# A selective-scan recurrence kept in rows of (state, batch), with decays transposed ahead and four tokens read per group

**Profile.** How to read it: one execution, slowest core, us unless ns; L and a number is a source line. 1 busy time by engine, 2 the same in 40 slices (tenths; PEclk the granted TensorE clock), 3 DMA queues, 4 the chain that set the end, 5 groups by cost and what they waited for, 6 DMA issues and landing times. The chain is left out here.

```text
span 5109.9 us, 89796 instructions
## 1 busy us (share of the span) xinstructions
PE 4056.3 (79%) x33676; PEld 2499.5 (49%) x33676; DVE 2293.9 (45%) x4413; ACT 1910.4 (37%) x3553; POOL 859.5 (17%) x868
## 2 busy tenths in 40 slices
PE   5996478589929994999975986499999984996298
PEld 3553345245514442555542433388888862553143
DVE  3664632344443323555642335355555443564332
ACT  2443012223314442433442447355555522443044
POOL 1110057111003442221201320000000001110032
PEclk8997689778959996999986997555555557997599
DMA  2220053121110002222201002400000011220100
GB/s 77 57 60 4 16 154 41 29 67 49 39 31 11 0 0 38 51 40 40 46 7 31 0 3 86 57 1 1 1 1 1 1 52 48 64 58 10 36 0 17
DMA packets 203478, 169.32 MB, mean 33 GB/s; under 512 B 93570, under 2 KB 178180, under 8 KB 198564
## 3 DMA queue, kind: packets, MB, share of 16 engines
q1 hardware_dynamic: 191860, 155.27, 12.3%
q0 software_dynamic: 11264, 8.92, 1.3%
HBM read 106.93 MB, written 52.46 MB: 31 GB/s over the span
## 5 line engine op out<-in xcount | busy, mean ns | idle before, releaser
L1537 PEld LDWEIGHTS ssm_y_ps<-ssm_c_blk,ssm_turned_sb 128*128 128x128 f32 x2048 | 468.3, 334 | 0.0
L601 ACT ACTIVATE att_prob<-att_slot 128x768 f32<-128x768 f32 (+1 forms) x384 | 283.6, 739 | 472.4 <-PE att_slot L494 320.3
L707 DVE TENSOR_REDUCE att_neg<-att_slot 128x6 f32<-128x768 f32 (+1 forms) x384 | 329.7, 861 | 245.2 <-PE att_slot L469 149.6
L1537 PE MATMUL ssm_y_ps<-ssm_c_blk,ssm_turned_sb 128*128 128x8 f32 x2048 | 438.9, 344 | 0.0
L2434 PE MATMUL e_out_ps<-e_hid,e_down_w 128*128 128x512 f32 x784 | 396.3, 595 | 2.0 <-POOL e_hid L2477 2.0
L1179 DVE TENSOR_REDUCE att_neg<-att_slot 128x6 f32<-128x768 f32 x256 | 244.7, 956 | 228.7 <-PE att_slot L975 225.0
L1100 ACT ACTIVATE att_prob<-att_slot 128x768 f32<-128x768 f32 x256 | 207.4, 810 | 330.6 <-PE att_slot L989 330.6
L1572 ACT ACTIVATE ssm_turned_sb<-ssm_turn_ps 128x512 f32<-128x512 f32 x256 | 152.9, 597 | 413.9 <-PE ssm_turn_ps L1525 413.9
L1515 PE MATMUL ssm_feed_ps<-ssm_b_blk,ssm_tok 32*128 32x256 f32 x1024 | 263.9, 670 | 49.3 <-DVE ssm_b_blk L1598 49.0
L2458 ACT ACTIVATE e_weight<-e_wb_ps 128x512 f32<-128x512 f32 x256 | 152.7, 597 | 397.0 <-PE e_wb_ps L2419 376.6
L1525 PE MATMUL ssm_turn_ps<-main_ident,ssm_states 128*128 128x128 f32 x1024 | 282.8, 432 | 9.4 <-DVE ssm_states L1623 9.4
(11 more groups left out here) (441 smaller groups left out, 7850.9 us busy)
## 6 DMA issues: line engine op xcount, KB each, us to landing
stack_rows<-att_parts SPq DMA_DIRECT2D x192, 96.0 KB, 2.3
att_qst<-stack_rows SPq DMA_DIRECT2D x96, 96.0 KB
att_kst<-stack_rows SPq DMA_DIRECT2D x96, 96.0 KB
att_qst<-stack_rows SPq DMA_DIRECT2D x96, 64.0 KB
att_kst<-stack_rows SPq DMA_DIRECT2D x96, 64.0 KB
e_gate_w<-in_m_gate_w SPq DMA_DIRECT2D x6, 1024.0 KB, 4.9
e_down_w<-in_m_down_w SPq DMA_DIRECT2D x6, 1024.0 KB, 9.4
diff_q<-att_parts SPq DMA_DIRECT2D x64, 96.0 KB, 2.1
```

The source lines that it names most:

```text
L601: act.activation(prob[(k // 2) % 2][:, 2 * (k % 2):2 * (k % 2) + 2, :], x[:, :, 0:SW], ACT.Exp, scale=SCALE).then_inc(sem("exped"), 1)
L707: dve.tensor_reduce(neg[:, 2 * k:2 * k + 2, :], x, AX.X, ALU.max, negate=True).then_inc(sem("maxed"), 1)
L1537: mm = pe.matmul(y_ps[t // W % 2][:, hf, t % W, g * B8:(g + 1) * B8], turned_sb[t % 2][:, GR * hf + g, :], c_blk[:, g * SEQ + t, :], start ...
```

**Starting point.**

- median of 3 runs: 5113.32 us (5103.67 to 5116.76)
- the profiled execution: 5111.76 us
- its span: 5109.9 us
- TensorE busy (matmuls): 4056.3 us, 79%
- VectorE busy: 2293.9 us, 45%
- ScalarE busy: 1910.4 us, 37%
- mean granted clock of TensorE: 0.79

**Computes.**

```python
def step(state, inp):                      # state: (16 sequences, 256 channels, 16 states)
    x_t, dt_t, B_t, C_t = inp
    dA = jnp.exp(jnp.clip(dt_t[:, :, None] * A[None], -10.0, 10.0))
    dB = dt_t[:, :, None] * B_t[:, None, :]
    state = jnp.clip(state * dA + x_t[:, :, None] * dB, -10.0, 10.0)
    y_t = jnp.einsum('bdn,bn->bd', state, C_t) + D * x_t
    return (state, y_t)
...
_, ys = jax.lax.scan(step, state0, (tm(x_in), tm(dt), tm(Bm), tm(Cm)))
```

**Change tried.** The state tile becomes (state, sequence) on the partitions, in two groups of eight sequences, and the 256 channels on the free axis. The feed exchanges its stationary and moving operands. The decays, still computed with channels on the partitions, are transposed by TensorE into PSUM ahead of their token, and VectorE reads them there. The states are no longer transposed or copied: C's diagonal of eight columns is the stationary operand and 256 columns of the state move, for four tokens at once, each into its own 32 rows of PSUM. ScalarE copies that result to SBUF, TensorE transposes it back, and ScalarE copies it to `y`, once per four tokens.

```diff
-        states = st.sb("states", [P, W, HF, L])
-        kept = st.sb("kept", [P, HF, L])
-        moved = st.sb("moved", [P, HF, L])
-        turned_sb = [st.sb(f"turned_sb{i}", [P, HF * GR, P]) for i in range(2)]
-        feed_ps = [st.ps(f"feed_ps{i}", [P, HF, L]) for i in range(4)]
-        turn_ps = [st.ps(f"turn_ps{i}", [P, HF * GR, P]) for i in range(2)]
-        y_ps = [st.ps(f"y_ps{i}", [P, HF, W, NBATCH]) for i in range(2)]
-        names = ("w_loaded a_done a_ready c_ready b_ready expd fed mult_done add_done stepped turned turn_copied "
-                 "read_out y_copied").split()
+        states = st.sb("states", [P, W, GR, D])
+        kept = st.sb("kept", [P, GR, D])
+        moved = st.sb("moved", [P, GR, D])
+        y_sb = st.sb("y_sb", [P, GR, D])
+        feed_ps = [st.ps(f"feed_ps{i}", [P, GR, D]) for i in range(4)]
+        decay_ps = [st.ps(f"decay_ps{i}", [P, GR, D]) for i in range(2)]
+        y_ps = st.ps("y_ps", [P, GR, D])
+        back_ps = st.ps("back_ps", [P, GR, HF, P])
...
-                for hf in range(HF):
-                    for n in range(2):
-                        p = t % 4 + n
+                for g in range(GR):
+                    for p in (t % 4, t % 4 + 1):
                         r = slice(32 * p, 32 * p + 32)
-                        mm = pe.matmul(feed_ps[p][:, hf, :], tok[r, v, hf * P:(hf + 1) * P],
-                                       b_blk[v % 2][r, 2 * h:2 * h + 2, :, :].rearrange("p g n b -> p (g n b)"), start=True, stop=True)
+                        mm = pe.matmul(feed_ps[p][:, g, :], b_blk[v % 2][r, 2 * h + g, :, :].rearrange("p n b -> p (n b)"),
+                                       tok[r, v, 0:D], start=True, stop=True)
                 mm.then_inc(sem("fed"), 1)
 
             def turn(t):
-                pe.wait_ge(sem("stepped"), t + 1)
+
+                if t % W == 0:
+                    pe.wait_ge(sem("expd"), 2 * (t // W) + 2)
                 if t >= 2:
-                    pe.wait_ge(sem("turn_copied"), t - 1)
-                for hf in range(HF):
-                    for g in range(GR):
-                        mm = pe.transpose(turn_ps[t % 2][:, GR * hf + g, :], states[:, t % W, hf, g * P:(g + 1) * P],
-                                          consts["ident"][:, :])
+                    pe.wait_ge(sem("mult_done"), t - 1)
+                for g in range(GR):
+                    for hf in range(HF):
+                        mm = pe.transpose(decay_ps[t % 2][:, g, hf * P:(hf + 1) * P],
+                                          decay[t // W % 2][:, hf, t % W, g * P:(g + 1) * P], consts["ident"][:, :])
                 mm.then_inc(sem("turned"), 1)
 
-            def read(t):
-                pe.wait_ge(sem("turn_copied"), t + 1)
-                if t == 0:
+            def read(q):
+                pe.wait_ge(sem("stepped"), QUAD * (q + 1))
+                if q == 0:
                     pe.wait_ge(sem("c_ready"), 1)
-                if t % W == 0 and t >= 2 * W:
-                    pe.wait_ge(sem("y_copied"), t // W - 1)
-                for hf in range(HF):
-                    for g in range(GR):
-                        mm = pe.matmul(y_ps[t // W % 2][:, hf, t % W, g * B8:(g + 1) * B8], turned_sb[t % 2][:, GR * hf + g, :],
-                                       c_blk[:, g * SEQ + t, :], start=True, stop=True)
+                    pe.wait_ge(sem("y_set"), 1)
+                if q >= 1:
+                    pe.wait_ge(sem("y_copied"), q)
+                for g in range(GR):
+                    for j in range(QUAD):
+                        t = QUAD * q + j
+                        mm = pe.matmul(y_ps[32 * j:32 * j + B8, g, :], c_blk[:, g * SEQ + t, :], states[:, t % W, g, :],
+                                       start=True, stop=True)
                 mm.then_inc(sem("read_out"), 1)
 
+            def turn_back(q):
+                pe.wait_ge(sem("y_copied"), q + 1)
+                if q >= 1:
+                    pe.wait_ge(sem("back_copied"), q)
+                for g in range(GR):
+                    for hf in range(HF):
+                        mm = pe.transpose(back_ps[:, g, hf, :], y_sb[:, g, hf * P:(hf + 1) * P], consts["ident"][:, :])
+                mm.then_inc(sem("y_turned"), 1)
+
+            turn(0)
             feed(0)
-            feed(2)
-            for t in range(SEQ + 2):
-                if 4 <= t + 2 < SEQ and t % 2 == 0:
+            turn(1)
+            for t in range(0, SEQ, 2):
+                if t + 2 < SEQ:
                     feed(t + 2)
-                if 1 <= t <= SEQ:
-                    turn(t - 1)
-                if t >= 2:
-                    read(t - 2)
+                    turn(t + 2)
+                if t % QUAD == 0 and t >= QUAD:
+                    read(t // QUAD - 1)
+                if t % QUAD == 2 and t >= QUAD:
+                    turn_back(t // QUAD - 1)
+                if t + 2 < SEQ:
+                    turn(t + 3)
+            read(NQ - 1)
+            turn_back(NQ - 1)
...
-                    act.wait_ge(sem("mult_done"), W * (v - 1))
+                    act.wait_ge(sem("turned"), W * (v - 1))
...
-            def copy_turned(t):
-                act.wait_ge(sem("turned"), t + 1)
-                if t >= 2:
-                    act.wait_ge(sem("read_out"), t - 1)
-                act.activation(turned_sb[t % 2][:, :, :], turn_ps[t % 2][:, :, :], ACT.Copy).then_inc(sem("turn_copied"), 1)
-
-            def copy_y(v):
-                act.wait_ge(sem("read_out"), W * (v + 1))
-                to = y[:, :, :].rearrange("p h (b t) -> p h t b", t=SEQ)[:, :, v * W:(v + 1) * W, :]
-                act.activation(to, y_ps[v % 2][:, :, :, :], ACT.Copy).then_inc(sem("y_copied"), 1)
+            def copy_y(q):
+                act.wait_ge(sem("read_out"), q + 1)
+                if q >= 1:
+                    act.wait_ge(sem("y_turned"), q)
+                act.activation(y_sb[:, :, :], y_ps[:, :, :], ACT.Copy).then_inc(sem("y_copied"), 1)
+
+            def copy_back(q):
+                act.wait_ge(sem("y_turned"), q + 1)
+                to = y[:, :, :].rearrange("p h (g b t) -> p g h t b", g=GR, b=B8)[:, :, :, QUAD * q:QUAD * (q + 1), :]
+                of = back_ps[:, :, :, :].rearrange("p g h (j x) -> p g h j x", j=QUAD)[:, :, :, :, 0:B8]
+                for g in range(GR):
+                    copied = act.activation(to[:, g], of[:, g], ACT.Copy)
+                copied.then_inc(sem("back_copied"), 1)
 
             decays(0, range(0, 32))
             for v in range(NWIN):
@@ -1582,48 +1606,52 @@
                     t = v * W + tt
                     if v + 1 < NWIN:
                         decays(v + 1, range(4 * tt, 4 * tt + 4))
-                    copy_turned(t)
-                    if tt == 2 and v >= 1:
-                        copy_y(v - 1)
-            copy_y(NWIN - 1)
+                    if t % QUAD == 2 and t >= 6:
+                        copy_y(t // QUAD - 1)
+                    if t % QUAD == 0 and t >= 8:
+                        copy_back(t // QUAD - 2)
+            copy_back(NQ - 2)
+            copy_y(NQ - 1)
+            copy_back(NQ - 1)
...
+            dve.memset(y_ps[:, :, :], 0.0).then_inc(sem("y_set"), 1)
...
-                if tt == 0:
-                    dve.wait_ge(sem("expd"), 2 * v + 2)
                 if t >= 1:
                     dve.wait_ge(sem("stepped"), t)
-                dve.scalar_tensor_tensor(out=kept[:, :, :], in0=decay[v % 2][:, :, tt, :], scalar=DECAY_MIN,
+                dve.wait_ge(sem("turned"), t + 1)
+                dve.scalar_tensor_tensor(out=kept[:, :, :], in0=decay_ps[t % 2][:, :, :], scalar=DECAY_MIN,
                                          in1=states[:, (t - 1) % W, :, :], op0=ALU.max, op1=ALU.mult).then_inc(sem("mult_done"), 1)
                 dve.wait_ge(sem("mult_done"), t + 1)
                 if t % 2 == 0:
                     dve.wait_ge(sem("fed"), t // 2 + 1)
                 dve.tensor_tensor(moved[:, :, :], kept[:, :, :], feed_ps[t % 4][:, :, :], ALU.add).then_inc(sem("add_done"), 1)
                 dve.wait_ge(sem("add_done"), t + 1)
-                if t >= W:
-                    dve.wait_ge(sem("turned"), t - W + 1)
+                if t >= W and t % QUAD == 0:
+                    dve.wait_ge(sem("read_out"), t // QUAD - 1)
                 dve.tensor_scalar(states[:, tt, :, :], moved[:, :, :], -LIM, LIM, ALU.max, ALU.min).then_inc(sem("stepped"), 1)
...
             dve.wait_ge(sem("stepped"), SEQ)
+            dve.wait_ge(sem("back_copied"), NQ)
```

More of the change, by code:

```diff
@@ L1456, in ssm_scan_stage @@
         st = Stage(nc, ctx, name)
-        NS, HF, W = 16, 2, 8
-        NWIN = SEQ // W
+        NS, HF, W, QUAD = 16, 2, 8, 4
+        NWIN, NQ = SEQ // W, SEQ // QUAD
         GR, B8 = 2, 8
-        L = NS * NBATCH
-        WIDE = HF * P + NS
+        L, D = NS * NBATCH, HF * P
+        WIDE = D + NS
         LIM, DECAY_MIN = 10.0, float(np.exp(np.float32(-10.0)))
@@ L1472, in ssm_scan_stage @@
```

(32 more changed lines are left out.)

**Effect.** The edit saved 7.5% of the run time.

The kernel after takes 4730.94 us (median of 4 runs, 4729.53 to 4736.41) against 5115.04 us for the kernel before in the same comparison: a ratio of 0.9252, 95% interval 0.9232 to 0.9272. It is 384 us faster.

What follows compares the result with a forecast made beforehand. TensorE was taken to bound the recurrence (883 us). Afterwards the stage would land between TensorE's 633 us at half clock and VectorE's 510 us, near 575 us: 308 us less, about 4810 us, range 4745 to 4895.

Steps and rivals of the forecast that it cites:

- a clock above 0.50 for only a part of the stage: Recurrence: TensorE's granted clock above 0.50 part of the time, putting the stage near 575 us, 308 us less.
- a floor of 633 us at half clock: Recurrence, TensorE at unchanged clock: 4.2 + 3.2 + 0.8 + 1.7 = 9.9 us per four tokens, 633 us in all.
- VectorE's floor of 510 us: Recurrence, VectorE's own work: 1.90 us per token plus 0.09 us for B's diagonal, about 510 us.
- denser streams: Recurrence, TensorE: streams denser after the change, given with the expectation of a clock above 0.50 for part of the stage.
- TensorE at half clock: Recurrence: feeds, turns, a turn of y and reads take TensorE 2.47 us per token at the same clock.
- 0.8 us for a turn: Recurrence, TensorE: four 128x128 transposes per token, about 0.8 us at clock 0.50; one such turn of y per four tokens.
- Side-by-side reads: Recurrence reads: 16 instructions into 32-column strips overlap as in attention, 0.1 us each, 1.7 us per four tokens.
- The strongest way to slower: Recurrence reads: strips do not overlap, 6.4 us per four tokens, stage 934 us, kernel about 5165 us; slower given 0.04.
- Turns ahead of the state: Recurrence: turns no longer stand between a state and the copy, so they can run ahead; no size given.

**Why the prediction was wrong.**

The forecast was 4810 us with a range of 4745 to 4895, and the kernel takes 4730.94 us. The direction was right, the size was not: for the recurrence 308 us less were forecast and 379 came. In what follows, a feed is the matmuls of the input term for two tokens, a turn the four 128x128 transposes of a token (of its state before, of its decays after), and a read the matmuls with C.

**The main cause.** The recurrence ran TensorE at a granted clock of 0.50, and the new reads bring it to 0.95 and more, up from the lower level of 1.2 GHz to that of 2.4 GHz; with that TensorE needs 6.55 us per four tokens and VectorE, with 7.9 us, sets the pace. The number that shows it: the old kernel, changed only so that each read streams 128 columns instead of 8, ran its recurrence at a clock of 1.00 and took 4756.55 us, 359 us less than before, although it does more work. With the same layout and 8 columns it took 5112.38 us, at 0.50. So wider reads, and with them the clock, are enough for 93% of what the change brought (359 / 384). That is not a share that adds up with others, as both kernels run close to the next limit: VectorE is busy for 89 of 100 us in the one and 95 in the other.

**The step that failed: a clock above 0.50 for only a part of the stage.** The forecast put the stage near 575 us, between a floor of 633 us at half clock and VectorE's floor of 510 us. The stage did not land between them: the clock stood at 0.50 for about the first 20 us, until shortly after the first read, and at 0.96 to 0.98 from there on, and the stage took 504 us, VectorE's floor. No kernel that was run held a middle level in the stage: behind its first 20 us or so each was at 0.50 or at 0.96 and more. The reason given, denser streams, pointed the right way for the reads, but the feeds and transposes with their 256 and 128 columns did not raise the clock by themselves. The reads are only 1.05 of every 7.9 us, and the level of feeds and transposes hangs on them as well: without the reads and what follows from them the new kernel ran at 0.50 through the whole stage while TensorE was busy in all of each 100 us.

**The range.** Its bottom lay above the forecast's own sum. VectorE's floor of 510 us against 883 us gives 5113 - 373 = 4740 us; the forecast put it at about 4750 and the range began at 4745. That floor itself was sized well: VectorE's period measured 504.2 / 255 = 1.98 us, where 1.90 + 0.09 had been summed.

**TensorE at half clock.** The forecast took 0.8 us for a turn and got 2.47 us per token. Measured at a clock of 0.50, two turns take 1.97 us and a feed 2.08 us, and the first read of the stage, which ran before the clock rose, took 1.90 us. An estimate from these is (2 x 2.08 + 4 x 0.98 + 1.90 + 0.98) / 4 = 2.74 us per token, about 700 us for the stage and 4930 us for the kernel, above the range's top of 4895. The turn was undersized: its 0.8 us was what remained of the round when the read's whole record was taken off, although the records of turn and read overlap there. It did not matter, since the clock did not stay there, and no kernel ran with the new reads at half clock throughout.

**Side-by-side reads.** The forecast took from strips of the same kind in the attention stage that four streams overlap, and gave a read 1.7 us at half clock. The overlap holds and the size is near: 1.90 us at 0.50 and 1.05 us at the upper level. With all four streams sent to one strip the same instructions took 3.62 us and the kernel 4776.87 us, 46 us more. The strongest way to slower that was named, strips that do not overlap, would thus not have made it slower: it would still have been 339 us faster, because even then the clock was 1.00. The price of that rival, 5165 us, had been summed with feeds and turns at half clock, and with 0.403 us for each stream, the length of one record; one behind the other they took 0.226 us each (3.62 / 16). The Trainium skill says in TensorE: Matmul & The Clock Gate, Part 3, that matmuls whose outputs begin at different multiples of 32 PSUM partitions run at the same time; the trace agrees, with 1.05 against 3.62 us.

**Turns ahead of the state.** The forecast named it and gave it no term. With the reads left out of both kernels, both at a clock of 0.50, the old order took 4788.51 us and the new one 4725.73 us (one run each): 63 us for decays that are transposed ahead instead of states that are transposed and copied behind. At the upper clock the old order with reads of 128 columns is 26 us behind the new one; how much of these 26 us is the order and how much the reads, no run tells.

**What to carry to other kernels.**

Where TensorE bounds a stage, read the granted clock before the instruction count. A full busy row at 0.50 whose matmuls load 128x128 of weights for a few columns is a candidate for swapping operands so that the wide side streams, or, as a small trial, for streaming more columns into a spare part of PSUM: here that alone gave 359 us. Taking such matmuls out instead is no test of this, as the clock stayed at 0.50 without them. When a forecast lies between two floors because of the clock, price each level by itself and put the range around the two, rather than between them; and see where the next engine's floor lies, as the gain ends there.

**What the runs showed that was not expected.**

The busy time of TensorE does not tell its clock. The Trainium skill, TensorE: Matmul & The Clock Gate, Part 1, describes the lower level as the state of an idle array, which sustained activity ends. Here TensorE's records cover 100 of 100 us at 0.50 (the new kernel without reads, and the old one), and 82 of 100 us at 0.97 (the new kernel); the measurement decides, and a full busy row does not tell which level was granted. Part 4 of that page says that transposes do not count as busy time for the clock in the way of other matmuls. The trace agrees as far as it goes: feeds and transposes by themselves stayed at 0.50 in both orders, though which of the two is at fault no run here tells.

Work can cost less than nothing. The old kernel without any read took 4788.51 us and with reads of 128 columns 4756.55 us: 2048 matmuls more, 32 us less.
